# Attention with conditioning: the rows of maxima of both heads of a pair on four partitions in a run

### Which function is being tuned?

```python
mod = silu(c) @ Wa + ba
sh_msa, sc_msa, g_msa, sh_mlp, sc_mlp, g_mlp = split(mod, 6, axis=1)
x = x + g_msa * attn(ln(x) * (1 + sc_msa) + sh_msa)     # causal, 16 heads
x = x + g_mlp * mlp(ln(x) * (1 + sc_mlp) + sh_mlp)      # silu, 144 -> 576 -> 144
```

### What was edited?

In `qkT` the slots of the first head of a pair start two rows further down, so that its two rows of maxima are rows 62 and 63; the second head's are 64 and 65, ahead of its slots. One DMA carries the four rows of a half. Both products now use rows 0 to 63 for the first head and 64 to 119 for the second, and the rows that hold no slot are set by memsets over the whole of `stack`.

```diff
-M_ROW = 6 * HD
+BASE = 2
+USED = BASE + 6 * HD
+M_FIRST, M_ROWS = HS - 2, 4
...
 def slots(q, k):
-    return q * HD, H * HS + (k - q) * HD
+    return BASE + q * HD, H * HS + (k - q) * HD
...
                 sp.wait_ge(s["mT_ev"], 2 * b + h + 1)
-                for n in range(2):
-
-                    r = 64 * n + M_ROW
-                    sp.dma_start(qkT[u][r:r + 2, 0, h * HH // 2:(h + 1) * HH // 2, :],
-                                 mT[h][n * HH:(n + 1) * HH, :]).then_inc(s[f"m_placed{h}"], 16)
+                sp.dma_start(qkT[u][M_FIRST:M_FIRST + M_ROWS, 0, h * HH // 2:(h + 1) * HH // 2, :],
+                             mT[h][:, :]).then_inc(s[f"m_placed{h}"], 16)
...
-                v.memset(view(stack[p], M_ROW, [[HS, H], [1, HS - M_ROW]]), 0.0)
-                v.memset(view(stack[p], H * HS + M_ROW, [[HS, H], [1, HS - M_ROW]]), -1.0)
+                v.memset(stack[p][:, 0:H * HS], 0.0)
+                v.memset(stack[p][:, H * HS:2 * H * HS], -1.0)
...
-            def operand(u, w, head, rows):
-                r = 64 * (head % 2)
-                return qkT[u][r:r + rows, w, head // 2, :]
+            def operand(u, w, head):
+                r = HS * (head % 2)
+                return qkT[u][r:r + (HS, USED)[head % 2], w, head // 2, :]
...
-                pe.wait_ge(s[f"m_placed{h}"], 32 * b + 32)
+                pe.wait_ge(s[f"m_placed{h}"], 16 * b + 16)
...
-                        last = mmul(bank[ST_BANK[n]][:, c * 128:(c + 1) * 128], operand(u, 1, head, M_ROW + 2),
-                                    operand(u, 0, head, M_ROW + 2), start=True, stop=True)
+                        last = mmul(bank[ST_BANK[n]][:, c * 128:(c + 1) * 128], operand(u, 1, head),
+                                    operand(u, 0, head), start=True, stop=True)
```

More of the change, by code:

```diff
@@ L84, in high_slots @@
         def high_slots(p, side):
-            offset = (Q_HIGH * HD, H * HS + K_HIGH * HD)[side]
+            offset = BASE + (Q_HIGH * HD, H * HS + K_HIGH * HD)[side]
             return view(stack[p], offset, [[HS, H], [HD, 3], [1, HD]])
@@ L91, in middle_slots @@
             offset, step = ((Q_MID * HD, (Q_MID2 - Q_MID) * HD), (H * HS + K_MID * HD, (K_MID2 - K_MID) * HD))[side]
-            return view(stack[p], offset, [[HS, H], [step, 2], [1, HD]])
+            return view(stack[p], BASE + offset, [[HS, H], [step, 2], [1, HD]])
         def flat(ap):
@@ L625, in evacuate_mT @@
                 act.wait_ge(s["mT_done"], 2 * b + h + 1)
-                if due(32 * b):
-                    act.wait_ge(s[f"m_placed{h}"], 32 * b)
+                if due(16 * b):
+                    act.wait_ge(s[f"m_placed{h}"], 16 * b)
                 a.copy(mT[h][:, :], m_slot[h][0:2 * HH, :]).then_inc(s["mT_ev"], 1)
@@ L848, in residuals @@
                 q = bank[B_QKV][:, 0:D].rearrange("p (h d) -> p h d", h=H).unsqueeze(2).to_broadcast([128, H, 2, HD])
-                v.tensor_tensor(middle_slots(p, 0), q, view(stack[p], Q_HIGH * HD, [[HS, H], [0, 2], [1, HD]]),
+                v.tensor_tensor(middle_slots(p, 0), q, view(stack[p], BASE + Q_HIGH * HD, [[HS, H], [0, 2], [1, HD]]),
                                 ALU.subtract).then_inc(s["qmid_ready"], 1)
@@ L1155, in scores_by_query @@
                         head = h * HH + 2 * c + n
-                        last = mmul(bank[k][:, c * 128:(c + 1) * 128], operand(u, 0, head, M_ROW), operand(u, 1, head, M_ROW),
+                        last = mmul(bank[k][:, c * 128:(c + 1) * 128], operand(u, 0, head), operand(u, 1, head),
                                     start=False, stop=True, skip_group_check=True)
```

### What does the profiler show before the change?

How to read it: one execution, slowest core, us unless ns; L and a number is a source line. 1 busy time by engine, 2 the same in 40 slices (tenths; PEclk the granted TensorE clock), 3 DMA queues, 4 the chain that set the end, 5 groups by cost and what they waited for, 6 DMA issues and landing times.

```text
span 312.8 us, 11903 instructions
## 1 busy us (share of the span) xinstructions
PE 286.0 (91%) x3584; PEld 227.2 (73%) x3584; DVE 217.1 (69%) x632; ACT 226.5 (72%) x612; POOL 198.5 (63%) x492
## 2 busy tenths in 40 slices
PE   5998999899998999999999897987899999999996
PEld 3445567676666767666667675765699999999995
DVE  5698668787887888888888788888267453535341
ACT  5334559887887988888889797866675757576763
POOL 7443378897896888888888798977735222222222
PEclk9996559999999999999999999999999999999999
DMA  3993336865654654654654956740203323242322
GB/s 79 285 216 76 69 78 89 119 108 101 130 83 89 123 101 87 125 99 87 128 98 90 133 97 103 127 89 15 41 4 73 72 43 67 47 63 51 64 49 57
DMA packets 88244, 28.57 MB, mean 91 GB/s; under 512 B 70048, under 2 KB 87891, under 8 KB 88212
## 3 DMA queue, kind: packets, MB, share of 16 engines
q1 hardware_dynamic: 88212, 28.17, 48.6%
HBM read 8.73 MB, written 2.40 MB: 36 GB/s over the span
## 4 chain that ended last, share of the span: by engine, by line
PE 49%; DMA 13%; ACT 10%; SPq 10%; DVE 8%; issue 7%; POOL 2%; ACTq 1%; POOLq 0%; DVEq 0%
PE bank L1346 13%; DMA qkT<-mT 8%; SPq L286 6%; DMA qkT<-stack 4%; ACT stack L611 3%; PE bank L1183 3%; PE bank L1329 3%; PE bank L1332 3%; PE bank L1331 3%; PE bank L1330 3%; ACT P L637 3%; SPq L296 3%; PE bank L1202 2%; DVE mx L859 2%; ACT mT L628 2%
## 5 line engine op out<-in xcount | busy, mean ns | idle before, releaser
L859 DVE TENSOR_REDUCE mx<-bank 128x4 f32<-128x512 f32 x128 | 82.0, 682 | 20.2 <-PE bank L1156 20.1
L637 ACT ACTIVATE P<-bank 128x512 f32<-128x512 f32 x128 | 72.6, 593 | 21.7 <-PE bank L1183 21.7
L447 POOL TENSOR_SCALAR_AFFINE_SELECT P<-P 128x512 f32<-128x512 f32 x128 | 79.3, 637 | 10.7 <-ACT P L637 10.6
L731 ACT ACTIVATE hT<-bank,b1c 128x256 f32<-128x256 f32 (+1 forms) x80 | 36.5, 474 | 27.6 <-PE bank L1332 27.6
L1346 PE MATMUL bank<-w,hT 128*128 128x144 f32 (+1 forms) x320 | 41.9, 286 | 0.0
L611 ACT CAST stack<-bank 128x432 bf16<-128x432 f32 x64 | 30.2, 525 | 15.3 <-PE bank L1128 14.8
L1346 PEld LDWEIGHTS bank<-w,hT 128*128 128x128 f32 (+1 forms) x320 | 40.2, 190 | 0.0
L410 POOL COPY tn<-tn 128x32 f32<-128x32 f32 x64 | 13.7, 214 | 36.1 <-DVE tn L820 32.5
L1183 PE MATMUL bank<-qkT 56*128 56x128 bf16 x512 | 26.0, 222 | 10.4 <-DMA qkT<-mT 8.9
L1202 PE MATMUL bank<-P,vx 128*20 128x128 f32 (+1 forms) x1024 | 34.7, 276 | 0.9 <-issue 0.3
L1183 PEld LDWEIGHTS bank<-qkT 56*128 56x128 bf16 x512 | 15.7, 96 | 23.4 <-DMA qkT<-mT 13.9
(11 more groups left out here) (160 smaller groups left out, 700.0 us busy)
## 6 DMA issues: line engine op xcount, KB each, us to landing
bcg<-gates SPq DMA_DIRECT2D x64, 72.0 KB, 3.0
out<-xr SPq DMA_DIRECT2D x15, 144.0 KB, 2.7
qkT<-mT SPq DMA_DIRECT2D x128, 2.0 KB
xr<-in_x SPq DMA_DIRECT2D x1, 1152.0 KB, 7.1
xr<-in_x SPq DMA_DIRECT2D x1, 576.0 KB, 4.9
w<-in_L_cond_W SPq DMA_DIRECT2D x2, 288.0 KB
qkT<-stack SPq DMA_TRANSPOSE x32, 4.3
xr<-in_x SPq DMA_DIRECT2D x1, 432.0 KB, 3.6
```

The lines of the kernel that those rows point to most:

```text
L447: g.affine_select(out=part, in_=part, compare_op=ALU.is_ge, fill=0.0, base=0, pattern=[[0, HH // 2], [1, 128]], channel_multiplier=-1).the ...
L637: a.activation(P[p][h][:, n * HH // 2:(n + 1) * HH // 2, :], bank[ST_BANK[n]][:, :].rearrange("p (h t) -> p h t", t=128), ACT.Exp, scale=S ...
L731: a.activation(hT[q][0:n, c, :], bank[h_bank(j)[c]][0:n, 0:256], ACT.Silu, bias=b1c[0:n, c:c + 1]).then_inc(s["silu_done"], 1)
L859: v.tensor_reduce(mx[:, h, n * HH // 2:(n + 1) * HH // 2], bank[k][:, :].rearrange("p (h t) -> p h t", t=128), AX.X, ALU.max)\
```

### How fast was the old version?

| | before |
|---|---|
| time, median of 3 runs | 311.76 us (311.06 to 313.32) |
| the profiled execution | 314.82 us, span 312.8 us |
| TensorE matmul busy | 286.0 us, 91% of the span |
| VectorE, ScalarE, GpSimd busy | 217.1, 226.5, 198.5 us |
| the same in 40 us of the attention stage (120 to 160) | 36.84 TensorE; 32.80, 34.45, 33.75 us |
| chain that ended last, by line | DMA into qkT from mT 8%, their issue (L286) 6% |
| issue of one of these DMAs, x128 | 616 to 1184 ns, median 631 |

### What was predicted before the run?

The prediction bounded the gain by TensorE's 8.9 us of waits for these DMAs in the attention loop, of which 6 us stay: 311.8 - 6 + 0.5 for memsets, about 306 us, range 300 to 312 us.

### Faster or slower?

The kernel now needs 2.7% less time.

| | before | after |
|---|---|---|
| time, median of 4 runs each | 312.54 us (311.06 to 316.24) | 303.77 us (302.07 to 305.66) |
| ratio, with its 95% interval | | 0.973 (0.9677 to 0.9783) |
| profiled execution, span | 312.8 us | 301.2 us |
| first scores by query, first scores by key start at | 24.43, 35.48 us | 24.57, 35.64 us |
| last scores by key start at | 221.5 us | 210.1 us |

The kernel became 2.7% faster. The start and the MLP are as long as they were; all of the gain lies between the first and the last scores. In the profiled executions this stretch is 11.6 us shorter; a step, the work on one sequence, takes 0.51 us less between 80 and 160 us, and gains less outside. A part of the 11.6 us may be TensorE's clock: between 40 and 50 us the granted clock was 0.69 of the full 2.4 GHz before and 1.00 after. The clock does not make the gain, though.

The account below looks back on a forecast made before the run.

Parts of the forecast that it names:

- The loop: Attention stage, two passes per sequence from scores by query to scores by key: dropping the first issue saves 0.65 us each.
- its 6 us: Gain expected in the attention stage: what stays of TensorE's 8.9 us of waits for the maxima's DMAs.
- The queue's relief: SyncE's queue gets back some 1.3 us a sequence, so the second half's maxima go out earlier.
- One DMA as long as each of two: Placing of the maxima: one DMA with twice the packets is issued and landed in about the time each of two took.
- A third taken back: Attention stage: exponentials holding the scores' banks, and busy VectorE, ScalarE and GpSimd, take back a third; 6 us stay.
- The longer operands: Scores by key: operands of 56 or 64 rows against 54 and 56 cost TensorE nothing, as columns stay 128.
- The memsets: At the start, four memsets grow from 160 to 1024 columns, adding 3.2 us; delay up to 1.5 us, counted 0.5.
- The way to the other side: Issue and flight grow with packets, one DMA lasts like two, memsets add 1.5 us: 313.3 us; slower by over 1% 0.07.

### Why was the prediction right on the time and wrong on the cause?

The forecast was 306 us, between 300 and 312; measured were 303.77. Point by point:

- **The loop.** The prediction took the chain of waits at its word: a loop from scores to maxima to their placing by DMA and back, with one issue of 0.65 us too many in each of two passes. This is the step that failed. The main cause is that SyncE's queue was full. Before, its issues and their own overhead filled a step of 5.91 us between 80 and 160 us, and it waited for others only 2.4 us of those 80; with 1.3 us of issues gone, the step is 5.40 us and the queue waits 11.6 us. Maxima that ScalarE had copied waited 1.95 and 1.44 us for the queue before (first and second half, medians between 80 and 160 us), and wait 0.24 us after. Five kernels show that what counts is how much the queue has to issue, wherever it stands. With two DMAs for each half but only the first two sequences' gates loaded the time was 305.1 us, and with the gates of two sequences in one DMA, all bytes moved, 307.2 us. With one DMA for the second half alone it was 305.9 us. With one DMA for each half and two idle issues behind each transpose it was 318.1 us, although the placing landed 1.99 and 1.73 us after its issue began, where the pair had taken 2.36 and 2.63. And with the old two DMAs in the new layout it was 312.5 us, beside 313.0 us of the kernel before. That the forecast of 306 us came so near the median is in part luck, as its 6 us were priced on a path that did not set the pace.
- **The chain's misreading.** In the chain of waits of the kernel before, an issue of the maxima is released by a copy of ScalarE (start us, length us, what):

```profile
143.43 0.26 ACT mT L628
143.69 0.58 SPq L286
```

  The timeline of the queue has this issue already running from 143.48 us, before that copy ended. The second half's maxima, which go out here, had been copied from 141.79 to 142.03 us; what ended at 143.36 us was the issue of the transpose. A releaser that ends after the work that it is said to release has begun is the wrong one. The queue's relief stood in the prediction, 1.3 us for each sequence, but as a side effect of which only an earlier second half was expected.
- **One DMA as long as each of two.** Held for the issue and failed for the flight. The issue took 657 ns at the median where it took 631. The landing came 2.10 us (first half) and 2.48 us (second half) after the issue began, at the median between 80 and 160 us, where that of the second DMA had come 1.67 and 1.77 us after its own. So of the 0.65 us that were to go, only 0.26 and 0.15 us went. The one placing on the chain of waits after, between 60 and 200 us, is an extreme (start us, length us, from its issue to its landing):

```profile
90.68 4.15 DMA qkT<-mT
```

- **A third taken back.** The prediction bounded the gain by the 8.9 us that TensorE lost to these DMAs, and let the exponentials and the other engines take a third of it. The gain was 8.8 us at the median, and TensorE's waits for the exponentials ahead of the scores by key show no new cost (0.7 us of its own idle time). The bound was not one. Between 80 and 160 us, with the clock full in both, TensorE had lost 4.8 us to these DMAs (total, times, longest):

```profile
PE bank L1183 <- DMA qkT<-mT: 4.8, 12, 1.1
```

  Yet the 13 steps there became 6.7 us shorter in all. A full queue delays every engine, and the waits that the trace puts down to one DMA are only part of that. What stands behind it appears to be TensorE itself: the kernel after, that with one DMA for the second half alone and that with nearly no gate loads end at the same step, 5.39 to 5.41 us, with TensorE busy 77.57 to 77.76 of 80 us. No run took work from TensorE to test this.
- **The longer operands.** Held: the matmuls of the scores by key took 216 ns at the median before and after, and the new layout with two DMAs came to a ratio of 0.9994 (0.9964 to 1.0023).
- **The memsets.** The prediction worked out 3.2 us more of memsets, at worst 1.5 us of delay, and counted 0.5. VectorE's timeline after shows them (start, duration, instruction):

```profile
1.74 0.48 DVE L757 MEMSET stack<- 128x512 uint32 x1 [0.15 <-issue]
2.39 0.91 DVE L758 MEMSET stack<- 128x1024 bf16 x1 [0.16 <-issue]
...
5.83 0.46 DVE L769 BATCH_NORM_STATS2 st<-xr 128x6 f32<-128x144 f32 x2
```

  The first statistics start 0.92 us later than the 4.91 us of before, but the first scores by query only 0.14 us later, at 24.57 us. The forecast's direction was right and its worst case of 1.5 us was not met: one memset of each pair ran at half the elements, so the four took 2.2 us more (2.78 against 0.62).
- **The way to the other side.** It wanted an issue and a flight that grow with the packets, so that one DMA takes as long as two and nothing is gained. The issue did not grow, 631 to 657 ns for twice the packets, but the flight did: the placing fell only from 2.36 to 2.10 us and from 2.63 to 2.48 us. So much of this came about, and the kernel gained 2.7% all the same, because the placing did not set the pace.

All kernels side by side, with medians of the first and the second half between 80 and 160 us (the kernel before took 312.5 us beside the kernel after, and 313.0 or 313.9 us beside the others):

| kernel | time, us | mean step, us | copied maxima wait for the queue, us | from the first issue to the landing, us |
|---|---|---|---|---|
| before: two DMAs for each half | 312.54 | 5.91 | 1.95, 1.44 | 2.36, 2.63 |
| new layout, two DMAs for each half | 312.48 | 5.91 | 1.99, 1.44 | 2.35, 2.60 |
| one DMA, an idle issue behind each | 319.99 | 6.14 | 2.53, 1.84 | 2.06, 2.51 |
| one DMA, two idle issues behind each transpose | 318.12 | 6.08 | 2.19, 2.42 | 1.99, 1.73 |
| two DMAs, gates of two sequences by one DMA | 307.24 | 5.63 | 1.24, 0.89 | 2.33, 2.53 |
| two DMAs for the first half, one for the second | 305.85 | 5.41 | 0.33, 0.35 | 2.34, 2.56 |
| two DMAs, gates of the first two sequences alone | 305.06 | 5.39 | 0.19, 0.23 | 2.29, 2.54 |
| after: one DMA for each half | 303.77 | 5.40 | 0.24, 0.24 | 2.10, 2.48 |

The step goes with the wait for the queue and not with the length of the placing.

On the page "Perfetto Trace Analysis" of the Trainium skill, the section on what "DMA-bound" means lists a sequencer whose track is solid with DMA slices as a bound of its own, apart from the DMA engines. The trace agrees: the queue before issued nearly without rest while the DMA engines were busy 54% of the stretch, and after the change they were busier, 63%.

### What carries over to other kernels?

Add up what one step issues on each DMA queue and set it against the length of the step before following the chain: a queue that waits for nobody is a bottleneck like any engine, and then every issue counts, whichever buffer it fills. Merge, batch or drop the issues that are easiest to take, and expect the gain to end at the next limit: here half of the relief already brought the step to 5.41 us, where all of it brought 5.40. To tell a full queue from a long wait, read how long finished data lies before its issue (1.95 and 1.44 us here, 0.24 us once the queue had room); or put idle issues where nobody waits for them closely, and look whether the step grows by what the queue has no room for.

### What did the hardware show that was not expected?

- The issue of a DMA was not a matter of its size: 0.63 us for 2 KB and 0.66 us for 4 KB of maxima between tiles, but 0.36 us for a gate load of 72 KB, 0.40 us for one of 144 KB, and 1.9 us for a transpose. The transpose is the largest tenant of the queue.
- How long a placing took went with what the queue had issued ahead of it. One DMA of 4 KB landed 2.48 us after its issue began when it was issued next after a transpose, and 1.73 us after with two copies of 2 KB issued between the two (medians between 80 and 160 us). An issue right behind it changed little: 2.06 and 2.51 us with one, 2.10 and 2.48 us in the kernel after. What delays it was not isolated.
- The memset of `stack` to 0 ran as 512 elements of uint32 in 0.48 us, that to -1 as 1024 of bf16 in 0.91 us. The Trainium skill's page "VectorE: DVE Perf Modes" says the same in its section on zero memsets issued as uint32: a zero can be written in words of four bytes, so with half the elements of bf16; the trace agrees with the two times.
